# Four states of each half of a scan go from GpSimd to TensorE one by one instead of as two sums

### Which function is being tuned?

```python
D_INNER, D_STATE = 256, 16
A = -jnp.exp(A_log)
deltaA = jnp.exp(delta[..., None] * A)
deltaB_x = delta[..., None] * Bp[:, :, None, :] * x[..., None]
def step(h, inp):
    dA, dBx, Ct = inp
    h = dA * h + dBx
    y = jnp.einsum('bn,bdn->bd', Ct, h)      # sum over the 16 states
    return (h, y)
...
return jnp.swapaxes(ys, 0, 1) + x * D_param
# then y * silu(z) @ out_proj_w.T, residual, layer norm, and the MLP:
h = silu(tlin(h, w1)) * tlin(h, w2); h = gelu(tlin(h, h1)); h = gelu(tlin(h, h2)); return tlin(h, w3)
```

### What does the change do?

Of the 16 states of a half, numbers 6, 7, 14 and 15 are no longer paired: GpSimd only multiplies them by C, and TensorE adds each by its own two matmuls (in the records four, two to a matmul). The `h` tiles get one semaphore each for "free" in place of one for the even and one for the odd tiles. The lists of all engines' pieces are set anew; the scans themselves, the products, and the number and size of all other pieces stay.

```diff
-            s_dA, s_dAfree, s_h, s_evenfree, s_oddfree, s_ch, s_acc, s_accfree = sems(
+            s_dA, s_dAfree, s_h, s_ch, s_cd, s_acc, s_accfree = sems("s_", "dA dAfree h ch cd acc accfree")
+            s_hfree = sems("s_hfree", "0 1 2 3")
+            DIRECT = frozenset([6, 7, 14, 15])
...
-            TENSOR = ("w3.1 +29- +31- turn0 turn1 u00 u01 out0 out1 u10 z00 +1 z01 z10 z11 +3 u11 bc0 T0 dt00 w1.0a +5 +7 "
-                      "w1.1a w1.2a w2.0a dt01 bc1 w2.1a w1.3a w2.2a w2.3a dt10 +9 dt11 h1.0a h1.1a +11 T1 h1.2a h1.3a +13 "
-                      "h2.0a +15 h2.1a h2.2a +17 h2.3a w3.0 w1.0b w1.1b +19 w1.2b w2.0b w1.3b w2.1b w2.2b +21 w2.3b h1.0b "
-                      "+23 h1.1b h1.2b +25 h1.3b h2.0b h2.1b +27 h2.2b h2.3b").split()
+            TENSOR = ("turn0 turn1 +29- +30- +31- w3.1 u00 u01 u10 out0 out1 z00 +1 z01 u11 z10 dt00 z11 +3 +5 T0 +6 w1.0a "
+                      "w1.1a bc0 +7 w1.2a w2.0a bc1 w2.1a dt01 w1.3a +9 w2.2a w2.3a dt10 dt11 h1.0a h1.1a T1 +11 h1.2a "
+                      "h1.3a +13 +14 h2.0a +15 h2.1a +17 h2.2a h2.3a w3.0 w1.0b w1.1b +19 w1.2b w2.0b w1.3b w2.1b w2.2b "
+                      "w2.3b +21 +22 h1.0b +23 h1.1b h1.2b h1.3b +25 h2.0b h2.1b h2.2b h2.3b +27").split()
...
-            GPSIMD = {2: ["yroot1"], 3: ["g0"], 4: ["g1", "g2"], 5: ["g3", "root"], 9: ["g4"], 10: ["g5", "g6", "g7"],
-                      15: ["soft00", "soft10"], 17: ["soft01"], 20: ["soft02"], 21: ["soft11"], 23: ["yroot0"],
-                      26: ["soft12", "xroot"]}
+            GPSIMD = {1: ["yroot1"], 2: ["g0", "g1"], 4: ["g2"], 5: ["root", "g3"], 6: ["g4"], 8: ["g5"], 9: ["g6"],
+                      10: ["g7"], 14: ["soft00"], 16: ["soft01"], 18: ["soft10"], 22: ["soft02", "soft11"], 23: ["soft12"],
+                      25: ["yroot0"], 26: ["xroot"]}
...
                         v.wait_ge(s_dA, 1).then_inc(s_dA, -1)
-                        if u % 2 == 0:
-                            v.wait_ge(s_evenfree, 1).then_inc(s_evenfree, -1)
-                        elif u % NS != 3:
-                            v.wait_ge(s_oddfree, 1).then_inc(s_oddfree, -1)
+                        if u % NS != 3:
+                            v.wait_ge(s_hfree[u % 4], 1).then_inc(s_hfree[u % 4], -1)
...
-                            if u % 2 == 0:
+                            if u % NS in DIRECT:
+                                product.then_inc(s_cd, 1)
+                            elif u % 2 == 0:
                                 product.then_inc(s_Cfree[u % RB], 1)
...
-                        if n == 1:
+                        if n < 2:
...
-                        pe.wait_ge(s_ch, 1).then_inc(s_ch, -1)
+                        if n in DIRECT:
+                            pe.wait_ge(s_cd, 1).then_inc(s_cd, -1)
+                            pe.sem_inc(s_Cfree[u % RB], 1)
+                        else:
+                            pe.wait_ge(s_ch, 1).then_inc(s_ch, -1)
                         for c in range(2):
                             mm = nc.tensor.matmul(acc[:, col[c]], ident, h[u % 4][:, col[c]], start=False, stop=n == NS - 1)
-                        mm.then_inc(s_acc if n == NS - 1 else s_oddfree, 1)
+                        mm.then_inc(s_acc if n == NS - 1 else s_hfree[u % 4], 1)
```

More of the change, by code:

```diff
@@ L926, in program @@
                 "q_", "slots shares routefree got gotfree moments norm ready keep store kept")
-            s_dA, s_dAfree, s_h, s_evenfree, s_oddfree, s_ch, s_acc, s_accfree = sems(
-                "s_", "dA dAfree h evenfree oddfree ch acc accfree")
+            s_dA, s_dAfree, s_h, s_ch, s_cd, s_acc, s_accfree = sems("s_", "dA dAfree h ch cd acc accfree")
+            s_hfree = sems("s_hfree", "0 1 2 3")
+            DIRECT = frozenset([6, 7, 14, 15])
             s_B, s_Bfree, s_C, s_Cfree = [[sem(f"s_{n}{c}") for c in range(RB)] for n in ("B", "Bfree", "C", "Cfree")]
@@ L960, in program @@
             AHEAD = frozenset("g0 g1 g2 g3 g4 g5 g6 g7 mix xroot xnorm".split())
-            TENSOR_0 = ("+1 turn0 turn1 u00 u01 +3 u10 z00 z01 z10 z11 +5 u11 bc0 +7 dt00 dt01 bc1 dt10 dt11 +9 +11 +13 +15 "
-                        "+17 +19 +21 +23 +25 +27").split()
+            TENSOR_0 = ("+1 turn0 turn1 u00 u01 +3 u10 z00 z01 z10 z11 +5 u11 bc0 +6 +7 dt00 dt01 bc1 dt10 dt11 +9 +11 +13 "
+                        "+14 +15 +17 +19 +21 +22 +23 +25 +27").split()
             SCALAR_0 = ("A4 A5 A6 A7 A8 xnorm turn0 turn1 u00 A9 u01 A10 u10 z00 z01 z10 z11 A11 u11 A12 bc0 A13 dt00 dt01 "
@@ L974, in program @@
-            SCALAR = ("turn0 A4 turn1 A5 A6 u00 A7 A8 u01 ynorm1 u10 A9 A10 A11 z00 z01 z10 A12 z11 u11 norm0 bc0 T0 dt00 "
[3 rows of a table removed]
-                      "h2.3b A35").split()
-            VECTOR = {0: ["w3.1"], 1: ["ystats1", "G1"], 3: ["out0"], 4: ["out1", "stats"], 9: ["w2.0a"],
-                      10: ["w2.1a", "w2.2a", "w2.3a"], 17: ["G0"], 21: ["w3.0", "ystats0"], 22: ["w2.0b"], 23: ["w2.1b"],
+            TENSOR = ("turn0 turn1 +29- +30- +31- w3.1 u00 u01 u10 out0 out1 z00 +1 z01 u11 z10 dt00 z11 +3 +5 T0 +6 w1.0a "
+                      "w1.1a bc0 +7 w1.2a w2.0a bc1 w2.1a dt01 w1.3a +9 w2.2a w2.3a dt10 dt11 h1.0a h1.1a T1 +11 h1.2a "
+                      "h1.3a +13 +14 h2.0a +15 h2.1a +17 h2.2a h2.3a w3.0 w1.0b w1.1b +19 w1.2b w2.0b w1.3b w2.1b w2.2b "
+                      "w2.3b +21 +22 h1.0b +23 h1.1b h1.2b h1.3b +25 h2.0b h2.1b h2.2b h2.3b +27").split()
@@ L981, in program @@
+            SCALAR = ("A4 turn0 turn1 A5 A6 u00 u01 ynorm1 A7 A8 A9 A10 u10 z00 z01 u11 z10 norm0 A11 dt00 A12 z11 T0 w1.0a "
[3 rows of a table added]
+                      "h2.3b").split()
+            VECTOR = {0: ["w3.1", "ystats1"], 2: ["G1"], 3: ["out0"], 4: ["out1", "stats"], 9: ["w2.0a"], 10: ["w2.1a"],
+                      11: ["w2.2a", "w2.3a"], 17: ["G0"], 21: ["w3.0", "ystats0"], 22: ["w2.0b"], 23: ["w2.1b"],
                       24: ["w2.2b", "w2.3b"], 25: ["mix"]}
-            GPSIMD = {2: ["yroot1"], 3: ["g0"], 4: ["g1", "g2"], 5: ["g3", "root"], 9: ["g4"], 10: ["g5", "g6", "g7"],
-                      15: ["soft00", "soft10"], 17: ["soft01"], 20: ["soft02"], 21: ["soft11"], 23: ["yroot0"],
-                      26: ["soft12", "xroot"]}
@@ L985, in program @@
-            SYNC = {0: ["route"], 1: ["residual"], 3: ["keep"], 10: ["rows"], 14: ["store1-"], 19: ["x"], 29: ["store0"]}
+            GPSIMD = {1: ["yroot1"], 2: ["g0", "g1"], 4: ["g2"], 5: ["root", "g3"], 6: ["g4"], 8: ["g5"], 9: ["g6"],
+                      10: ["g7"], 14: ["soft00"], 16: ["soft01"], 18: ["soft10"], 22: ["soft02", "soft11"], 23: ["soft12"],
+                      25: ["yroot0"], 26: ["xroot"]}
+            SYNC = {0: ["route", "residual"], 2: ["keep"], 5: ["store1-"], 10: ["rows"], 19: ["x"], 29: ["store0"]}
@@ L1404, in prologue @@
                             v.sem_inc(s_Cfree[c], 1)
-                        v.sem_inc(s_evenfree, 2)
-                        v.sem_inc(s_oddfree, 1)
+                        for c in range(3):
+                            v.sem_inc(s_hfree[c], 1)
                         v.sem_inc(s_accfree, 1)
@@ L1477, in summed @@
                             g.wait_ge(g_sum, 1).then_inc(g_sum, -1)
-                            g.sem_inc(s_evenfree, 1)
+                            g.sem_inc(s_hfree[summing[0] % 4 - 1], 1)
                             g.sem_inc(s_ch, 1)
```

### What does the profiler show before the change?

The page is one execution under the profiler, slowest core; times in us unless marked ns, Lnnn a source line. Parts: engine busy times, 40 slices in busy tenths (PEclk is TensorE's granted clock), DMA queues, the critical chain, the costliest instruction groups (busy, mean ns, idle before and its releaser), DMA issues. The chain is left out here.

```text
span 2464.5 us, 26679 instructions
## 1 busy us (share of the span) xinstructions
PE 1738.2 (71%) x6288; PEld 972.6 (39%) x6288; DVE 1470.6 (60%) x1862; ACT 1165.4 (47%) x1468; POOL 1568.3 (64%) x1055
## 2 busy tenths in 40 slices
PE   7946886100299456538878878888887888887888
PEld 6845664100188322113433333343343343343344
DVE  4646665500011127796896887887886797878820
ACT  1443442000144146516756757757756757655322
POOL 1238885077400237987978978968977976977710
PEclk9967888555599777769999989999999999998989
DMA  2600000021144124656655655765655655666600
GB/s 68 240 21 1 1 1 0 30 96 46 67 164 161 64 88 164 223 189 212 217 196 192 219 200 186 231 197 192 222 192 169 230 200 182 213 221 209 210 14 9
DMA packets 119099, 353.58 MB, mean 143 GB/s; under 512 B 17057, under 2 KB 33881, under 8 KB 118688
## 3 DMA queue, kind: packets, MB, share of 16 engines
q1 hardware_dynamic: 110752, 336.02, 40.4%
q0 software_dynamic: 8192, 15.89, 2.0%
HBM read 309.63 MB, written 43.12 MB: 143 GB/s over the span
## 5 line engine op out<-in xcount | busy, mean ns | idle before, releaser
L1533 POOL TENSOR_TENSOR m_h<-m_h,m_Cs 128x1024 f32<-128x1024 f32 x256 | 606.6, 2375 | 181.3 <-POOLq L1532 158.1
L1308 DVE TENSOR_TENSOR_SCAN m_h<-m_dA,ps 128x1024 f32<-128x1024 f32 x256 | 585.2, 2286 | 90.0 <-DVEq L1305 71.2
L1593 PE MATMUL ps<-m_h,const 128*128 128x512 f32 x512 | 266.9, 651 | 110.4 <-PEq L1591 110.4
L1296 DVE TENSOR_TENSOR ps<-m_Bs,ps 128x1024 f32<-128x1024 f32 x256 | 313.6, 1225 | 49.0 <-DVEq L1292 41.6
L1145 ACT ACTIVATE m_dA<-m_delta,m_rate 128x1024 f32<-128x1024 f32 x256 | 282.3, 1142 | 58.7 <-ACTq L1142 54.6
L1539 POOL TENSOR_TENSOR m_h<-m_h 128x1024 f32<-128x1024 f32 x128 | 302.8, 2366 | 10.0
L1490 POOL DMA_INDIRECT m_got<-slot_outs,m_slots x128 | 124.1, 970 | 228.7 <-POOLq L1488 188.1
L1673 PE MATMUL ps<-m_hb,wf 128*128 128x512 f32 x448 | 216.2, 634 | 45.0 <-PEq L1580 40.9
L810 DVE COPY e_ye<-ps 128x640 f32<-128x640 f32 x32 | 26.4, 825 | 313.8 <-DVEq L809 313.8
L1673 PE MATMUL ps<-m_ha,wf 128*128 128x512 f32 x448 | 202.1, 602 | 9.7 <-PEq L1580 9.5
L1593 PEld LDWEIGHTS ps<-m_h,const 128*128 128x128 f32 x512 | 101.2, 205 | 256.3 <-issue 256.3
(11 more groups left out here) (238 smaller groups left out, 3041.8 us busy)
## 6 DMA issues: line engine op xcount, KB each, us to landing
m_Bs<-bc_rows SPq DMA_DIRECT2D x256, 512.0 KB, 4.9
m_Cs<-bc_rows SPq DMA_DIRECT2D x256, 512.0 KB, 4.2
slot_rows<-zeros SPq DMA_DIRECT2D x20, 512.0 KB, 15.5
e_xe<-slot_rows SPq DMA_DIRECT2D x16, 640.0 KB, 3.9
slot_outs<-e_ye SPq DMA_DIRECT2D x32, 320.0 KB, 2.1
a_x<-x_dram SPq DMA_DIRECT2D x8, 512.0 KB, 4.5
x_res<-X SPq DMA_DIRECT2D x8, 512.0 KB, 5.6
e_we<-moe_dram SPq DMA_DIRECT2D x16, 256.0 KB, 2.7
```

Of the source, the lines that this page charges most:

```text
L1296: product = nc.vector.tensor_tensor(dBx, Bs[u % RB][:], dxp, ALU.mult)
L1308: nc.vector.tensor_tensor_scan(h[u % 4][:], dA[u % RA][:], dBx, 0.0, ALU.mult, ALU.add)._wait_ge(v_product, 1).then_inc(v_scan, 1)
L1533: product = nc.gpsimd.tensor_tensor(h[u % 4][:], h[u % 4][:], Cs[u % RB][:], ALU.mult)
L1593: mm = nc.tensor.matmul(acc[:, col[c]], ident, h[u % 4][:, col[c]], start=False, stop=n == NS - 1)
```

### What were the times without the change?

| what | value |
|---|---|
| median of 3 runs (lowest to highest) | 2467.32 us (2465.57 to 2470.83) |
| the profiled execution's own time | 2466.33 us |
| its span in the profile | 2464.5 us |
| busy in the span: TensorE, GpSimd, VectorE, ScalarE | 1738.2, 1568.3, 1470.6, 1165.4 us |
| first and last scan start at | 920.5 and 2341.9 us |

### What did the forecast say?

The prediction took the ring between GpSimd, TensorE and VectorE to bound the scan body, GpSimd mostly pacing it. Of 9.5 us freed per body about 4 would remain, over 7 to 8 bodies 30 us: 2437 us, range 2405 to 2475.

### Did it help?

The edit hardly moved the run time (-0.29%).

| | before | after |
|---|---|---|
| median (lowest to highest) | 2467.96 us (2462.58 to 2474.29) | 2461.53 us (2452.99 to 2466.67) |
| ratio after / before | | 0.9971, 95% interval 0.9957 to 0.9985 |
| span of the profiled execution | 2464.5 us | 2457.5 us |

The account below looks back on a forecast made before the run.

Parts of the forecast that it names:

- the sign: Whole kernel: faster, at a chance of 0.68, against 0.12 for the same and 0.20 for slower.
- GpSimd sets the pace for most of a body.: Scan stage: GpSimd has next to no gap for most of a body; VectorE sets the pace where it mixes experts' rows.
- the 4 us per body: Scan stage: gain taken as a little under half of 9.5 us freed per body, over 7 to 8 bodies: 30 us.
- A body of about 168 us.: Scan stage: body length against which busy times were set, GpSimd and TensorE 141 us each, VectorE 132 to 135.
- The 76 us that leave GpSimd: Scan stage: 32 sums at 2.37 us each leave GpSimd, 9.5 us per body and 76 us in the kernel.
- the 8.4 us per body that TensorE gets: Scan stage: 4 more additions per body at 2.1 us; TensorE goes from 141 to about 149 busy us of 168.
- The new lists could move this either way.: Engines' piece orders: not followed piece by piece, could move the time either way; no size given.
- The way to the other side.: Tiles 6, 14, 22, 30 freed later plus TensorE's extra 8.4 us outweigh sums by 3 us per body: about 2490 us.

Follow-up runs that it names:

- narrow: Additions of states 6 and 14 cover 64 of 512 columns per bank; against the kernel before: old lists 0.9985, new lists 0.9941, new lists with w3.1 ahead 0.9883.

### Why was the prediction wrong?

The prediction had the sign right and the size wrong by a factor of nearly five: 2437 us were forecast and 2461.53 measured. The time lies within the range of 2405 to 2475 us, but the gain is 6.4 us and not 30, and it does not come from where it was expected, so the right sign is luck.

**The main cause.** What the change gains, its new lists could have gained without the move of the sums. With the new lists, all sums left on GpSimd and one place in TensorE's list set right (the last MLP layer's products ahead of the last additions, as in the old list), the kernel took 2441.98 us, 0.9905 of before; with the four states moved to TensorE as well, 2444.04 us, again 0.9905. There the move adds nothing. The change as made keeps those products behind the last additions. That costs 0.66% (0.9905 to 0.9971, 16 us), and so 0.9% of gain became 0.3%.

**"GpSimd sets the pace for most of a body."** This is the step that failed, and with it the 4 us per body that the move was to bring. It was read from GpSimd's near lack of gaps. With the four states moved, the sums' absence was priced by leaving out most of the extra additions of TensorE. With the new lists and the last layer's products ahead, GpSimd without a quarter of its sums (77 us of its work) brought 4 us: 2437.60 us for 2441.98. With the old lists it brought nothing that can be told from none: 2466.87 us against 2467.32, ratio 0.9985, 1 within the interval. GpSimd, once freed, waits with the others: with the old lists its waits ahead of its products grew from 158.1 to 236.8 us. Part of that is for tiles of C that came free late (further below), so with the old lists the sums may be worth more than that run shows. VectorE's longest waits in the first half of a body are for another chain with the new lists, the products of the MLP, which go one behind the other through TensorE, ScalarE and VectorE (7.8 us at the first of the second layer's products, `w2`, after the change; 10.15 us in the run with the last layer's products put ahead). With the old lists and direct states, moving three additions ahead of the MLP's first product started that product 5.4 us later in the body and cost 0.7% more (2499.95 against 2484.47 us).

**"A body of about 168 us."** A body takes about 180 us; the stretches of 168 us do not begin at the same unit of successive bodies. The busy times per body were thus too small by a fifteenth; that alone would not have changed the answer.

**The 76 us that leave GpSimd, and the 8.4 us per body that TensorE gets.** Both were right as busy time: GpSimd's sums fell by 76.8 us (302.8 to 226.0), TensorE's additions rose by 64 us, 8 per body. But busy time was set against busy time. With the old lists the longer additions cost 0.84% (0.9985 narrow to 1.0069 full), 18 us by the medians; with the new lists, and the last layer's products ahead, about 0.2%, and the sums' absence gave about as much.

**"The new lists could move this either way."** They were named and left out of the sum, and they decided it. With the states in pairs and the last layer's products behind the last additions, as the new list has it, they cost 0.62%: TensorE stood 6.32 us idle in front of the last pair's addition at the border of two bodies, and VectorE 7.11 us behind it. The Trainium skill's page "PSUM — Partial Sum Buffer", section "Engine vs sequencer instructions", says that matmuls start and complete in program order; the trace agrees, since the last layer's products ran right behind that addition, and with the two exchanged ahead of it, in the run that was 1.6% faster. Only in this order did the sums matter: without the last pairs' sums the wait shrinks to 0.88 us, and moving all four sums is worth 0.91% (1.0062 to 0.9971), 1.2% with the extra additions made narrow (0.9941). The four direct states heal a wait that the new list itself had made.

**The way to the other side.** Forecast were about 2490 us, if tiles 6, 14, 22 and 30 came free later and TensorE's extra work weighed more. With the old lists the direct states did take 2484.47 us. The additions' time is part of it (0.84%, as above). The `h` tiles are not: VectorE waited 82.0 us for free ones in the scan stage before, and 82.2 us in that run. Moving additions ahead freed them earlier (50.3 us of waits), but made the kernel slower. Another release did come later, which the prediction did not name: the change leaves it to TensorE to free the C tile of a direct state, SyncE loads the tiles of B and C in order, and VectorE's waits for tiles of B grew from 41.6 to 62.5 us. With the changed lists they are 32.3 us. What this release costs by itself was not tried.

**What stays open** is which moves in the new lists bring the 0.95%. By the half bodies of the two profiles (all states in pairs, last layer's products ahead, against before), 10.7 us come in the first halves (725.3 to 714.6) and 16.1 us in the second (713.9 to 697.8). VectorE's mixing of the experts' rows, which stands in the second halves, took 69.7 us in the scan stage for 80.0 before, so up to 10 of the 16 us may lie there. Moving only GpSimd's last softplus step away from it did not shorten it (78.8 us) nor change the time (ratio 1.0004), so this is not shown. In the same two profiles TensorE stood idle 45 us before and 11 us with the new lists ahead of the products of the MLP layer behind the gate (`h1`); what brings that, and what it is worth, was not tried either. The 33 more table loads of ScalarE at 1.28 us are in the kernels of ratio 0.9905 too; what they cost was not tried alone.

### What carries over to other kernels?

Where several engines work through fixed lists and three of them are 80 to 85% busy, an engine with few gaps need not set the pace: price a move by taking its work away alone, before it is paid for on another engine, and look which tiles come free at another point by it. When a change comes with new orders, take the two apart in both directions; here each part lost 0.6 to 0.7% alone, and the lists' gain was lost in one place of one list. Look first at the borders of the loop, where an instruction of an in-order queue that waits for the slowest chain may stand ahead of one that another engine needs now.

### What did the runs show of the hardware?

VectorE's mixing, 16 instructions on 128x128 tiles, took 11.0 us in the kernel before and 8.7 us in the changed one, with the same operands; at 860 us in the trace before, where no GpSimd operation ran beside it, the 16 took 4.5 us. In the kernel before the single instructions took 337 ns at least, 344 in the median and 2547 at most, and a GpSimd operation on a 128x1024 tile took 2.35 us. In a mixing of 11.0 us three instructions took about 2.5 us each, in one of 8.7 us two: each was held up by about one operation of GpSimd. The Trainium skill's page "SBUF — State Buffer", section "SBUF: two separate sides", says that the two share a pair of ports as an exclusive lock, that an operation of VectorE with two inputs in SBUF needs it against one of GpSimd that reads SBUF, and that the one that comes second is blocked for the whole of the other's instruction; these durations agree with it.
